# Three moved waits in a graph attention and expert kernel: the tables' pieces, the merge's preparation, the nodes' gathers

**Profiler page.** How to read it: one execution, slowest core, us unless ns; L and a number is a source line. 1 busy time by engine, 2 the same in 40 slices (tenths; PEclk the granted TensorE clock), 3 DMA queues, 4 the chain that set the end, 5 groups by cost and what they waited for, 6 DMA issues and landing times. The chain is left out here.

```text
span 3149.1 us, 36328 instructions
## 1 busy us (share of the span) xinstructions
PE 2284.8 (73%) x8642; PEld 1544.3 (49%) x8642; DVE 2271.1 (72%) x3546; ACT 1026.8 (33%) x2822; POOL 1902.1 (60%) x2041
## 2 busy tenths in 40 slices
PE   0837777777777777777777777777775554579997
PEld 0514444544444444444444444444443332568886
DVE  7958888887778888977778888878776553712223
ACT  2713333333333333333333333333332121433332
POOL 3847777777776777777767777777765442553000
PEclk9958878878887888888878887888877676579999
DMA  8446666667666666657656666666669982210000
GB/s 254 163 137 176 180 179 185 172 170 209 173 170 180 174 170 182 179 168 207 181 163 179 182 174 171 179 202 177 178 169 125 131 105 56 73 31 10 20 20 32
DMA packets 341609, 471.12 MB, mean 150 GB/s; under 512 B 115596, under 2 KB 262718, under 8 KB 341170
## 3 DMA queue, kind: packets, MB, share of 16 engines
q0 software_dynamic: 90000, 262.14, 33.9%
q1 hardware_dynamic: 250578, 206.73, 22.9%
q10 hardware_dynamic: 848, 0.26, 0.0%
HBM read 380.17 MB, written 88.72 MB: 149 GB/s over the span
## 5 line engine op out<-in xcount | busy, mean ns | idle before, releaser
L1005 POOL DMA_INDIRECT src_in<-t_node_rows,rec_in x1760 | 1679.3, 954 | 762.3 <-issue 527.1
L1067 PE MATMUL p_sum<-weighted,hot 128*128 128x264 f32 x3520 | 1117.7, 472 | 326.2 <-issue 184.8
L1067 PEld LDWEIGHTS p_sum<-weighted,hot 128*128 128x128 f32 x3520 | 787.6, 233 | 656.3 <-issue 333.6
L1208 DVE SCALAR_TENSOR_TENSOR prod<-p_enc,near 128x512 f32<-128x512 f32 x880 | 561.7, 678 | 81.1 <-ACT near L1134 75.7
L1258 DVE TENSOR_TENSOR weighted<-src_in,p_turn 128x1024 f32<-128x1024 f32 x440 | 533.9, 1214 | 111.5 <-PE p_turn L1056 78.1
L1212 DVE TENSOR_REDUCE dots<-prod 128x32 f32<-128x1024 f32 x440 | 536.9, 1220 | 15.2
L1045 PE MATMUL p_pick<-win,hotT 128*128 128x272 f32 x880 | 379.1, 518 | 49.4 <-DMA win<-t_node_rows 48.0
L1155 ACT COPY sums<-p_sum 128x264 f32<-128x264 f32 x440 | 164.5, 374 | 721.1 <-PE p_sum L1067 716.9
L1134 ACT COPY near<-p_pick 128x272 f32<-128x272 f32 x440 | 169.8, 386 | 703.3 <-PE p_pick L1045 703.3
L1038 PE MATMUL p_enc<-expander,attrT 30*128 30x256 bf16 x1760 | 316.8, 306 | 48.6 <-DMA attrT<-t_block_attr 48.3
L1038 PEld LDWEIGHTS p_enc<-expander,attrT 30*128 30x128 bf16 x1760 | 174.0, 121 | 168.4 <-issue 89.5
(11 more groups left out here) (334 smaller groups left out, 1793.1 us busy)
## 6 DMA issues: line engine op xcount, KB each, us to landing
win<-t_node_rows SPq DMA_DIRECT2D x440, 136.0 KB
t_block_sums<-sums SPq DMA_DIRECT2D x110, 528.0 KB
places<-t_block_places SPq DMA_DIRECT2D x110, 256.0 KB, 5.5
src_in<-t_node_rows,rec_in POOLq DMA_INDIRECT x1760, 3.1
attrT<-t_block_attr SPq DMA_DIRECT2D x330, 36.0 KB
t_node_rows<-out_rows SPq DMA_DIRECT2D x49, 136.0 KB, 1.7
x<-in_x SPq DMA_DIRECT2D x4, 1536.0 KB, 25.8
out_x<-x SPq DMA_DIRECT2D x48, 128.0 KB
```

What stands on the lines that cost most here:

```text
L1005: pool.indirect_dma_start(src[:, q.par, b, k, :], None, scr["rows"], bass.IndirectOffsetOnAxis(ap=rec_i[:, q.s % ROWS_RING, b, k:k + 1], a ...
L1067: last = nc.tensor.matmul(p_sum[b % 2][:, 0:ROW], hot[:, q.par, b, :], weighted[:, b, k, :], start=(k == 0), stop=(k == W - 1))
L1208: nc.vector.scalar_tensor_tensor(prod[:, 2 * half:2 * half + 2, :], p_enc[(PAIRS * b + half) % len(p_enc)][:, :, :], 0.0, near[:, q.par, b ...
```

**Old kernel.**

- median of 3 runs: 3157.13 us
- profiled execution, its own time: 3150.86 us
- its span: 3149.1 us
- mean granted TensorE clock: 0.82
- TensorE busy: 2284.8 us (73%)
- VectorE busy: 2271.1 us (72%)
- GpSimd busy: 1902.1 us (60%)
- ScalarE busy: 1026.8 us (33%)
- the loop's gathers, GpSimd: 1760, 1679.3 us, 954 ns each
- the loop's sums, TensorE: 3520 products, 1117.7 us

**Task.**

```python
def gnn(x, W, a_src, a_dst, edge_W, edge_b, bias, edge_attr, src, dst):   # 8 heads of 32
    h = (x @ W.T).reshape(n, 8, 32)
    alpha = einsum(h[src], a_src) + einsum(h[dst], a_dst)
    alpha = alpha + sum(relu(edge_attr @ edge_W.T + edge_b) * h[dst], axis=-1)
    alpha = where(alpha >= 0, alpha, 0.2 * alpha)
    ex = exp(alpha - segment_max(alpha, dst)[dst])
    attn = ex / segment_sum(ex, dst)[dst]
    return segment_sum(h[src] * attn[..., None], dst) + bias

x = x + gnn(layernorm(x), ...)
x = x + ffn(layernorm(x))      # gelu(x @ W1) @ W2 of the two best experts, layer norm over the sum
```

**Change tried.** There are three parts. `expand` is called inside VectorE's body, between the preparation of block 2 of the next step and the weighing of block 0, where it followed the whole body. `prepare_merge` follows the last step's weighing, where it stood between the last two steps, and the merge's six early gathers wait until everything is weighed. In the epilogue GpSimd waits ahead of every sixth gather from the 18th on until VectorE has taken the statistics of all but 12 of the tiles gathered before.

```diff
@@ edge_loop, gpsimd, last()
                 assert early_steps <= STEPS - 2 * RING
+                pool.wait_ge(s["weighted"], Q * STEPS)
+                nc.gpsimd.sem_inc(s["waited_by_pool"], 1)
                 pool.wait_ge(keep["items_loaded"], 64)
@@ edge_loop, vector
-            def body(q, ahead=True):
+            def body(q, ahead=True, between=None):
...
                 fall(q)
                 if ahead:
                     front(n, 2)
+
+                if between:
+                    between()
                 weigh(q, 0)
                 if ahead:
                     front(n, 3)
                 weigh(q, 1)
...
             def last():
                 body(straight(STEPS - 2))
-                prepare_merge()
                 body(straight(STEPS - 1), False)
                 for b in range(2, Q):
                     weigh(straight(STEPS - 1), b)
+                prepare_merge()
...
             for i in range(GROUPS - 1):
                 for u in range(turn):
-                    body(straight(RING + i * turn + u))
-                    expand(i, u)
+                    body(straight(RING + i * turn + u), between=lambda: expand(i, u))
@@ epilogue, gpsimd
                     rows = P if t < TILES - 1 else LASTROWS
+
+                    if t >= 18 and t % 6 == 0:
+                        pool.wait_ge(s["stats"], t - 12)
                     pool.indirect_dma_start(acc[0:rows, t, :], None, scr["sums"],
```

**Estimate beforehand.** The prediction took GpSimd's 16 gathers (20 us) as the floor of a 21.5 us step, with a ring of waits making the difference. Sum: 3157 - 25 - 5 + 2 = 3129; expected 3130 us, range 3085 to 3162.

**Effect.** Change in run time: +0.73%.

The kernel after the change took 3177.41 us (median of 10 runs, 3174.82 to 3197.87), the kernel before beside it 3157.06 us (10 runs). The ratio is 1.0073, with a 95% interval of 1.0052 to 1.0095: 23 us slower (1.0073 x 3157), where 27 us faster was forecast. The execution that was profiled took 3164.52 us, less than any of the timed ones, so its trace holds only 13.7 us of the loss in its span (3162.8 against 3149.1 us).

The account below looks back on a forecast made before the run.

Parts of the forecast that it names:

- The piece fills VectorE's wait for the exponentials: Edge loop: the table's piece ahead of the first weighing fills VectorE's wait for the exponentials, 24.3 us in 79 steps.
- The slow sum gets its clock back: Edge loop: less TensorE idle time ahead of block 2's sum (3.46 us at low clock, 2.02 at upper); 25 us less.
- The strongest way to the other side: Edge loop: late first weighing holds GpSimd's next first group, 0.3 us in 96 steps, near 3182 us; chance of slower 0.12.
- The last step starts 5 us earlier, and the preparation hides: Loop's end: last step starts 5 us earlier, merge preparation hides behind the last sums and stores; 5 us less.
- The nodes' gathers cost about 2 us: Nodes' stage: gather 18 waits for tile 5's statistics; with its like later, about 2 us more.

**Why the prediction was wrong.**

**The main cause of the outcome is the place of the tables' pieces.** Moved alone ahead of block 0's weighing they made the kernel 24 us slower (ratio 1.0077, 1.0053 to 1.0101); the whole change made it 23 us slower (1.0073, 1.0052 to 1.0095). There they make the weighing late; TensorE's sums and picks behind it come late and at the lower clock, and GpSimd, whose gathers set the step, is held: in the trace of that kernel the 57 steps with a piece grew by 27 us, and GpSimd stood idle 21 us more in them. The other two parts cost less: the loop's end alone 9 us (4 to 14), the nodes' waits alone 5 us with an interval that holds zero. The three sum to more than the change; their intervals are wide enough for it, and what the long steps at the end give back (6 us in the trace after) may not add up either, which was not tried.

**"The piece fills VectorE's wait for the exponentials": right, and worth nothing.** That wait went from 24.3 to 4.0 us in 1700 us of the loop. VectorE was not what the step waits for: in the kernel before it stood waiting for gathers in 65 of 79 steps. What it saved it waited longer for the gathers (123.4 to 176.2 us). Behind the body the piece lay in that wait and was free as far as the trace shows: steps with a piece took 21.19 us there, those without one 21.31 us.

**"The slow sum gets its clock back": the step that failed.** The forecast counted 25 us from it, 0.5 to 1 us in half of the steps. TensorE ran block 2's sum at its lower clock for 98% of the 57 steps with a piece before (3.49 us on average) and for 68% after (3.12 us): a small gain, with 0.4 us more off block 3's (2.63 to 2.25 us). But the piece now holds back the weighing, and a gap opens in the middle of TensorE's step. Block 0's sum behind it, always at the upper clock before (2.02 us), took 3.30 us on average and was slow in 81% of these steps, and block 1's took 2.49 us against 2.02. The four sums of a step together grew from 10.2 to 11.2 us. A step of the kernel with the pieces alone shows what hangs on it:

```profile
1157.86 3.86 PE L1067 MATMUL p_sum<-weighted,hot 128*128 128x264 f32 x8 [2.49 <-issue]
...
1162.61 1.27 PE L1045 MATMUL p_pick<-win,hotT 128*128 128x272 f32 x2
...
1163.92 0.39 ACT L1134 COPY near<-p_pick 128x272 f32<-128x272 f32 x1 [1.79 <-PE p_pick L1045]
...
1165.12 0.94 POOL L1005 DMA_INDIRECT src_in<-t_node_rows,rec_in  x1 [1.76 <-ACT near L1134]
...
1167.17 0.27 PE L1051 MATMUL p_turn<-ident,row_top 128*32 128x128 f32 x1
...
1167.48 1.22 DVE L1258 TENSOR_TENSOR weighted<-src_in,p_turn 128x1024 f32<-128x1024 f32 x1 [0.17 <-PE p_turn L1051]
```

TensorE was idle 2.49 us, sums block 0 in 3.86 us instead of 2.02 (granted clock 0.50 in that stretch), picks 0.5 us slower (1.27 against 0.72 us), and the copy of that pick frees GpSimd's second group 1.46 us too late (1.76 us idle, of which 0.30 us stands ahead of every gather). The same pick and sum in a step of the kernel before, at a granted clock of 1.00:

```profile
1305.51 0.72 PE L1045 MATMUL p_pick<-win,hotT 128*128 128x272 f32 x2
1306.97 2.02 PE L1067 MATMUL p_sum<-weighted,hot 128*128 128x264 f32 x8 [0.73 <-ACT hot L1114]
```

Over all timed runs the mean granted clock says the same: 0.822 before, 0.812 with the pieces moved, 0.812 after the whole change. The Trainium skill, "TensorE: Matmul & The Clock Gate", section "What's actually happening", says that "the default state is throttled, and activity releases the throttle"; these traces agree in that the sums behind the moved gap are the slow ones (0% to 81% for block 0).

**The gathers beside the piece were left out of the forecast.** The loop's steps follow a ring: tops, third group of gathers, fourth group, landing, scores. Its terms in the steps with a piece, in us, averaged over the 57 steps of each trace:

| kernel | tops to third group | third group | fourth group, four gathers | last gather to scores | scores to tops | sum |
|---|---|---|---|---|---|---|
| before | 5.00 | 5.61 | 4.69 | 4.91 | 0.98 | 21.19 |
| after | 5.35 | 5.45 | 5.02 | 4.69 | 0.99 | 21.51 |
| pieces alone, ahead of block 0 | 5.29 | 5.57 | 5.06 | 4.77 | 0.98 | 21.67 |
| pieces behind block 0 | 5.08 | 5.58 | 4.92 | 4.75 | 0.98 | 21.31 |
| pieces ahead of block 1 | 5.30 | 5.61 | 4.70 | 4.97 | 0.98 | 21.56 |

With the pieces ahead of block 0 two terms grow, the way from the tops to the third group and the fourth group itself, and the landing gives a little back. Without a piece beside it the fourth group takes 4.70 us everywhere. VectorE's piece slows GpSimd's issue, plainly so in the kernel with the pieces alone:

```profile
1349.46 1.41 POOL L1005 DMA_INDIRECT src_in<-t_node_rows,rec_in  x1 [0.30 <-issue]
...
1350.79 1.76 DVE L206 TENSOR_TENSOR kept_planes<-kept_planes,l_parts 128x1536 f32<-128x1536 f32 x1
1351.18 2.48 POOL L1005 DMA_INDIRECT src_in<-t_node_rows,rec_in  x1 [0.30 <-issue]
```

A gather that takes 0.95 us alone took 2.48 us beside this instruction. The Trainium skill, "GPSIMD Engine Reference", section "1. Specifications", lists GpSimd's interfaces to the on-chip memory as shared with VectorE, with contention from instructions that read two inputs there; the trace agrees for this one. Before, the pieces met the first group of the step after the next and slowed it by 14 us over the 57 steps, where time was to spare; now they meet the last group before the scores. Yet this is not most of the loss. With only the pieces that move words ahead of block 0 (27 steps, fourth group slower by 0.14 us a step) the kernel was 13 us slower; with only those that handle attributes (30 steps, 0.55 us a step) it was 14 us slower. What both share is a late weighing and a gap in TensorE's work. GpSimd's own balance says so too. In the trace with all pieces alone ahead of block 0 the 57 steps grew by 27 us: its gathers took 7 us more, and it stood idle 21 us more (beyond the 0.30 us ahead of every gather), 31 us more ahead of the first two groups and 10 us less ahead of the other two.

**The strongest way to the other side was named, and for a reason that is only partly right.** It said that a late weighing of block 0 holds GpSimd's first group for 0.3 us in 96 steps and ends at 3182 us; 3177 us was measured. The hold is there: GpSimd's first group waited in 34 of the 57 steps with a piece, 0.24 us a step on average, and in none before; its second group waited in 35. In the trace these steps lost 0.31 us each (17.9 us over 57). But there are 57 such steps, not 96 (57 x 0.3 = 17 us), the rest of the loss lies at the loop's end and in the runs that were slower than the profiled one, and lateness of block 0 is not needed: with the pieces ahead of block 1, where block 0 is on time, the kernel was 28 us slower (1.0090, 1.0070 to 1.0110). There block 1's sum, slow in 42% of these steps, stands in front of the next step's first turn, which starts 0.6 us behind the tops instead of 0.06, and the ring loses 0.30 us between the tops and the third group. Right behind block 0's weighing the pieces cost least, 11 us. Three things are thus seen to act in the traces, each in its place: slowed gathers in the ring, TensorE's lower clock behind the gap, and sums that stand in front of the next turn or pick. How the 24 us divide between the last two stays open, since no run held the clock fixed. The mean clock alone doesn't order the kernels: 0.817 at 28 us, 0.813 with the words alone at 13 us, and with the pieces right behind block 0's weighing 0.826, above the 0.822 of the kernel before, at 11 us slower. The stated range, 3085 to 3162 us, left out the 3182 us of the other way that it named and gave a chance of 0.12.

**"The last step starts 5 us earlier, and the preparation hides": mostly wrong.** The forecast let the last gathers land 4.4 us after their last issue (they take 4.9 us on average in the middle of the loop). With nothing between the last two steps the scores still started 8.7 us after it (the preparation alone moved) and 9.7 us after it (the whole change), against 9.5 us before, so the 8.6 us of preparation had been all but free between the steps. With the preparation alone moved, the last step starts about 2 us sooner and the stretch behind it is 2 us longer: 3144.93 us in a single run, against 3143.59 us. The rest of the loss at the end comes with the six early gathers, to which the forecast gave no price: with them issued behind the last weighing it is 4 us more (13.7 to 17.7 us) before the merge starts, and the merge then waits 1.3 to 2.0 us longer for its loads of the tops.

**"The nodes' gathers cost about 2 us": right.** With only these waits in, the stretch from the merge to the experts grew from 107.0 to 108.9 us in the trace. The timed runs cannot show it: 5 us, with an interval from -3 to 12.

**What to carry to other kernels.**

Work that fills an engine's wait is free only where it stands; ask what the wait's own end depends on before moving it. Find the ring that sets the period, list its terms from the trace, and put filler in front of the wait for the ring's slowest member, not in front of an instruction that releases one. A wait that another engine sees as idle time in the middle of its work can cost it its clock, and DMA issues just ahead of the end of a program block can cost more than they look: here six of them cost 4 us.

**What the hardware did that was not expected.**

- The four gathers of a step's last group took 4.70 us in a row, averaged over the loop, to within 0.01 us in every kernel, unless VectorE ran a piece beside them; a single one then took up to 2.48 us instead of 0.95.
- The scores of the last step started 9.7 us after their last gather had been issued, with VectorE idle for 7.02 us of it, beside a median of 2.8 us from issue to landing over the whole kernel after.
- Six indirect gathers were issued behind the last weighing; the last of them ended at 2631.6 us, and the next block started at 2639.6 us, 8.0 us later, though no wait of the program names them there. With these gathers issued early it started 4.7 us after the last VectorE instruction of the loop.
